# Five expert tiles of each expert layer computed inside the tail of the layer before it, with the tile table made in three pieces and a layer's weights loaded by SyncE

### What is the reference?

```python
def _L0_ffn_ref(hidden_states, router_w, gate_w, up_w, down_w):
    ...
    route = jax.nn.sigmoid(x @ router_w)
    max_ind = jnp.argmax(route, axis=1)
    max_prob = jnp.take_along_axis(route, max_ind[:, None], axis=1)
    out = jnp.zeros_like(x)
    for e in range(num_experts):
        mask = (max_ind == e)[:, None]
        h = jax.nn.silu(x @ gate_w[e]) * (x @ up_w[e])
        out = out + jnp.where(mask, h @ down_w[e], 0.0)
    out = out * max_prob
    return out.reshape(hidden_shape)

x = L0_attn_a_u
x = x + _L0_attn_a_ref(_layernorm(x, axis=-1), ...)      # Mamba-2
x = x + _L0_ffn_ref(_layernorm(x, axis=-1), ...)
x = x + _L0_attn_b_ref(_layernorm(x, axis=-1), ...)      # Griffin
x = x + _L0_ffn_ref(_layernorm(x, axis=-1), ...)
```

### What does the change do?

Of the tokens of the first six slots (1536 tokens, 8 experts) at least five full tiles of 128 can be formed. Their part of the table (`dve_early`) is made in the last slot of Mamba and of Griffin, from counts of six slots, and the five tiles are computed there, between the last steps of that slot's router, in an order written out by hand for each engine. The rest of the table is made in three pieces (`dve_A`, `dve_B`, `dve_C`) between the tiles' operations. The `keep_busy` matmuls there and at the start of the expert phases are removed. The expert phase starts with tile 5, and its loop is the same for the remaining tiles. PSUM banks are now common to all phases, and the tile buffers share their memory with `xnT` of Mamba and eight buffers of Griffin. The Griffin weights are loaded from the SyncE queue, four pieces after each tile from tile 5 on, and the ScalarE pieces that scale them come two after each of the tiles 12 to 15. The operations of a tile (`pe_up`, `dve_h` and the like) are the old ones, now separate functions. Griffin's changes, cut here but for its `pe_end` and `dve_end`, mirror those of Mamba.

```diff
-PIECES = 3
+EARLY = 5
+EARLY_STS = NS - 2
...
+    def pe_counts(pe, s, wait_cum, wait_hot, hot):
+
+        if s == NS - 1:
+            pe.wait_ge(group_step, 1)
+        wait_cum(pe)
+        pe.matmul(cols, c["ones"][:, :], r["cum"][:, 0, :], start=True, stop=False)
+        wait_hot(pe)
+        pe.matmul(cols, c["ones"][:, :], hot[:, 0, :], start=False, stop=False)
+        pe.matmul(cols, c["ones"][:, :], hot[:, 1, :], start=False, stop=True).then_inc(counts_ps, 1)
...
+    def dve_early(v):
+
+        n = [0]
+        step = stepper(v, n)
         v.wait_ge(counts_ps, 1)
+        step(v.tensor_copy(so_far, cols))
+        step(v.tensor_tensor(early_over, wide(so_far, 2 * EARLY_STS),
+                             c["thresh"][:, 1:1 + 2 * EARLY_STS].unsqueeze(1).to_broadcast([P, E, 2 * EARLY_STS]), ALU.is_ge))
+        step(v.tensor_reduce(full, early_over, AX.X, ALU.add))
+        step(v.tensor_tensor_scan(full_ends, c["ones"][:, 0:E], full, 0.0, ALU.mult, ALU.add))
+        step(v.tensor_scalar(full_spare, full, -1.0, float(ROOM), ALU.mult, ALU.add))
+        step(v.tensor_tensor(early_past, c["tile_no"][:, 0:EARLY].unsqueeze(2).to_broadcast([P, EARLY, E]), rep(full_ends, EARLY),
+                             ALU.is_ge))
+        step(v.tensor_reduce(early_expert, early_past, AX.X, ALU.add))
+        step(v.tensor_tensor(early_past, early_past, rep(full_spare, EARLY), ALU.mult))
+        step(v.tensor_reduce(early_skip, early_past, AX.X, ALU.add))
+        step(v.tensor_tensor(early_row, early_skip, c["tile_no"][:, 0:EARLY], ALU.add))
+        step(v.tensor_scalar(rows[:, 0:EARLY], early_row, float(P), c["part"][:, :], ALU.mult, ALU.add))
...
+    def dve_A(v):
+        n = [EARLY_SIDE]
+        step = stepper(v, n)
+        v.wait_ge(counts_ps, 2)
+        step(v.tensor_copy(counts, cols))
+        step(v.tensor_tensor(over, wide(counts, NT), c["thresh"][:, :].unsqueeze(1).to_broadcast([P, E, NT]), ALU.is_gt))
+        step(v.tensor_reduce(need[:, :], over, AX.X, ALU.add))
...
+        step(v.tensor_tensor(spare[:, 0:E - 1], early[:, 1:E], need[:, 0:E - 1], ALU.subtract))
...
+    def dve_B(v):
+        n = [A]
+        step = stepper(v, n)
+        step(v.tensor_scalar(tile, c["tile_no"][:, 0:L], last, None, ALU.min))
+        step(v.tensor_tensor(past, tile.unsqueeze(2).to_broadcast([P, L, E]), rep(ends[:, :], L), ALU.is_ge))
...
+    def dve_C(v):
+        n = [B]
+        step = stepper(v, n)
+        step(v.tensor_scalar(spare[:, 0:E - 1], spare[:, 0:E - 1], float(ROOM), None, ALU.add))
...
+            if t == 0 and s == NS - 1:
+                pe_counts(pe, s - 2)
...
+            if (s, t) == (NS - 1, 1):
+                pe.wait_ge(sz_done, after(NT))
+                M["pe_x"](pe, 0)
+                G["table_made"](pe)
+                pe.wait_ge(xc_done, after(3 * NS))
+                first = M["pe_gate"](pe, 0)
             pe_ygT(pe, s, t)
+            if (s, t) == (NS - 1, 1):
+                pe.wait_ge(M_done, after(NT))
+                pe.wait_ge(bt_done, after(NT))
+                M["pe_gate_up"](pe, 0, first)
...
         def pe_end(pe):
             R1, R2, R3 = R["pe"]
-            spare = winT[:, 0, 0:512]
+            x, up, hT, down = (M["pe_" + n] for n in "x up hT down".split())
             R3(pe, NS - 2)
-            keep_busy(pe, 3, b[5], c, spare)
+            x(pe, 1)
+            pe.wait_ge(y2_done, after(NT))
+            hT(pe, 0)
+            up(pe, 1)
             R1(pe, NS - 1)
+            pe.wait_ge(S_done, after(NT + 1))
+            down(pe, 0)
             R2(pe, NS - 1)
-            keep_busy(pe, 2, b[5], c, spare)
+            x(pe, 2)
+            hT(pe, 1)
+            up(pe, 2)
+            pe_counts(pe, NS - 1)
             R3(pe, NS - 1)
-            pe_group(pe)
+            down(pe, 1)
+            x(pe, 3)
+            hT(pe, 2)
+            up(pe, 3)
+            down(pe, 2)
+            x(pe, 4)
+            hT(pe, 3)
+            up(pe, 4)
+            down(pe, 3)
 
 
         def act_setup(act):
...
         def act_end(act):
+            x, silu = M["act_x"], M["act_silu"]
+            silu(act, 0)
+            x(act, 1)
             R["act_rows"](act, NS - 1)
+            silu(act, 1)
             for piece in R["act"]:
                 piece(act, NS - 1)
+            for n in range(2, EARLY):
+                x(act, n)
+                silu(act, n)
...
+            if not ahead:
+                G["early"](v)
+                M["dve_pick"](v, 0)
+                M["dve_pick_again"](v, 0)
+                G["early_side"](v)
...
+            else:
+                M["dve_x"](v, 0)
             dve_y2(v, s, 1)
...
         def dve_end(v):
             R0, _, R2, R3 = R["dve"]
+            rows, h, y, hT = (M["dve_" + n] for n in "x h y hT".split())
+            dve_soft(v, 1)
+            rows(v, 1)
+            h(v, 0)
             dve_x(v, NS - 1, 1)
             R0(v, NS - 1)
             R3(v, NS - 2)
             R["dve_shift"](v, NS - 1)
-            dve_soft(v, 1)
-            for piece in (R2, R3):
-                piece(v, NS - 1)
-            dve_group(v)
+            hT(v, 0)
+            rows(v, 2)
+            h(v, 1)
+            y(v, 0)
+            hT(v, 1)
+            R2(v, NS - 1)
+            rows(v, 3)
+            h(v, 2)
+            R3(v, NS - 1)
+            G["A"](v)
+            hT(v, 2)
+            y(v, 1)
+            G["B"](v)
+            h(v, 3)
+            M["dve_norm"](v, 4)
+            G["C"](v)
+            M["dve_pick"](v, 5)
+            hT(v, 3)
+            y(v, 2)
+            h(v, 4)
 
...
+            if (s, t) == (NS - 1, 1):
+                g_.wait_ge(z_ps, after(NT))
+                M["pool_load"](g_, 0)
             pool_state(g_, s, t)
             pool_y(g_, s, t)
+            if (s, t) == (NS - 1, 1):
+                M["pool_load_again"](g_, 0)
+                M["pool_load"](g_, 1)
...
         def pool_end(g_):
             R0, R2, R3, R4 = R["pool"]
+            load, load_again, store = (M["pool_" + n] for n in "load load_again store".split())
             R2(g_, NS - 2)
+            load(g_, 2)
             R3(g_, NS - 2)
             R0(g_, NS - 1)
             pool_scatter(g_, NS - 2)
+            load(g_, 3)
+            load_again(g_, 1)
+            store(g_, 0)
             R4(g_, NS - 2)
-            for piece in (R2, R3, pool_scatter):
-                piece(g_, NS - 1)
+            R2(g_, NS - 1)
+            load(g_, 4)
+            pool_scatter(g_, NS - 1)
+            load_again(g_, 2)
+            store(g_, 1)
+            g_.wait_ge(r["scattered"]["ra_"], 32 * NS)
+            load(g_, 5)
+            load_again(g_, 3)
+            store(g_, 2)
 
         def sp_cs_out(sp, k):
 
...
-
-            @block.tensor
-            def _(pe):
-                for s in w["loaded"][1:]:
-                    pe.wait_ge(s, 16)
-                keep_busy(pe, 5, b[5], c, w["gate"][:, 0, 0, :])
-                pe_x(pe, 0)
-                tiles(pe, pe_up, pe_down)
...
+    with nc.Block() as block:
+
+        @block.tensor
+        def _(pe):
+            M["pe_x"](pe, EARLY)
+            M["pe_hT"](pe, EARLY - 1)
+            count = load_count(pe)
+            with pe.Fori(EARLY, count) as s:
+                pe_tile(pe, s)
+            M["pe_down"](pe, load_last(pe))
+
+        @block.scalar
...
+        def _(act):
+            M["act_x"](act, EARLY)
+            first = NT if scales else EARLY
+            for s in range(EARLY, first):
+                act_tile(act, s)
+                n = s - (NT - len(scales) // 2)
+                if n >= 0:
+                    for piece in scales[2 * n:2 * n + 2]:
+                        piece(act)
...
+        def _(sp):
+            if aside:
+                aside(sp)
+            for n, piece in enumerate(loads):
+                if n % 4 == 0:
+                    sp.wait_ge(xs_done, after(EARLY + 1 + n // 4))
+                piece(sp)
...
         def pe_end(pe):
+            R1, R2, R3 = R["pe"]
+            x, up, hT, down = (M["pe_" + n] for n in "x up hT down".split())
             pe_down(pe, NS - 1)
-            for piece in R["pe"]:
-                piece(pe, NS - 1, 1)
-            pe_group(pe)
+            G["table_made"](pe)
+            pe.wait_ge(S["m_done"], after(KU * NS))
+            up(pe, 0)
+            x(pe, 1)
+            R1(pe, NS - 1, 1)
+            hT(pe, 0)
+            second = M["pe_gate"](pe, 1)
+            R2(pe, NS - 1, 1)
+            M["pe_gate_up"](pe, 1, second)
+            x(pe, 2)
+            down(pe, 0)
+            hT(pe, 1)
+            pe_counts(pe, NS - 1)
+            R3(pe, NS - 1, 1)
+            up(pe, 2)
+            x(pe, 3)
+            down(pe, 1)
+            hT(pe, 2)
+            up(pe, 3)
+            x(pe, 4)
+            down(pe, 2)
+            hT(pe, 3)
+            up(pe, 4)
+            down(pe, 3)
 
...
         def dve_end(v):
```

(226 more changed lines are left out.)

303 lines of the change are left out of this document (130 added, 173 removed).

### What did one profiled run look like?

One profiled execution on the slowest core, in us unless ns is written; L12 is line 12 of the kernel. 1 busy time (PEld: TensorE's weight loads), 2 busy tenths in 40 slices (PEclk: granted clock), 3 DMA queues, 4 the chain that ended last, 5 costly groups with the idle time before them and its releaser, 6 DMA issues. The chain is left out here.

```text
span 890.0 us, 12853 instructions
## 1 busy us (share of the span) xinstructions
PE 755.0 (85%) x3222; PEld 548.8 (62%) x3223; DVE 454.6 (51%) x1221; ACT 361.0 (41%) x763; POOL 385.3 (43%) x560
## 2 busy tenths in 40 slices
PE   2589889989987698899958789999999875999994
PEld 2476666767755345456635578888888663566663
DVE  2824767787675522334424565567565533334442
ACT  1474577777773111112203566446654331111110
POOL 2123457666575246644434232443332212355443
PEclk9967999999998698989999999999999896999998
DMA  7491376795110025322222000000000001122221
GB/s 227 156 304 62 126 205 181 185 243 151 60 60 13 25 78 172 60 61 70 71 66 83 1 0 1 13 12 12 12 1 13 13 12 31 48 68 69 65 66 54
DMA packets 45469, 70.11 MB, mean 79 GB/s; under 512 B 7016, under 2 KB 33008, under 8 KB 45424
## 3 DMA queue, kind: packets, MB, share of 16 engines
q1 hardware_dynamic: 31696, 42.03, 16.2%
q0 software_dynamic: 9088, 25.44, 10.0%
q10 hardware_dynamic: 4640, 2.13, 0.9%
HBM read 42.71 MB, written 26.87 MB: 78 GB/s over the span
## 5 line engine op out<-in xcount | busy, mean ns | idle before, releaser
L1718 PE MATMUL gb<-g_x1nT,g_up_W 128*128 128x256 f32 x384 | 86.5, 382 | 6.0 <-ACT g_x1nT L1818 6.0
L1454 PE MATMUL f_b<-down,f_hT 128*128 x336 | 83.9, 394 | 4.6 <-DVE f_hT L1492 2.6
L1465 ACT ACTIVATE f_sg<-f_b 128x512 f32<-128x512 f32 x42 | 25.1, 597 | 150.2 <-PE f_b L1439 150.2
L1718 PEld LDWEIGHTS gb<-g_x1nT,g_up_W 128*128 128x128 f32 x384 | 71.7, 190 | 17.0 <-ACT g_x1nT L1818 5.7
L1439 PE MATMUL f_b<-gate,f_xT 128*128 x168 | 80.7, 603 | 1.7 <-ACT f_xT L1460 1.1
L1514 POOL DMA_INDIRECT f_xres<-slots_in,f_rows_now x42 | 40.6, 966 | 93.2 <-DVE f_y L1502 90.8
L1439 PE MATMUL f_b<-up,f_xT 128*128 x168 | 78.9, 592 | 0.0
L1454 PEld LDWEIGHTS f_b<-down,f_hT 128*128 128x128 f32 x336 | 62.7, 197 | 14.0 <-issue 6.6
L1488 DVE TENSOR_TENSOR f_h<-f_sg,f_b 128x512 f32<-128x512 f32 x42 | 28.9, 687 | 73.7 <-PE f_b L1439 63.4
L967 DVE SCALAR_TENSOR_TENSOR mb<-xpre,conv_w,mb 128x256 f32<-128x256 f32 x144 | 59.8, 482 | 6.9 <-ACT mb L773 6.7
L1508 POOL DMA_INDIRECT f_xin<-slots_in,f_rows_now x46 | 45.3, 984 | 38.9 <-DVE f_rows_now L1478 17.6
(11 more groups left out here) (346 smaller groups left out, 1618.2 us busy)
## 6 DMA issues: line engine op xcount, KB each, us to landing
slots_in<-zeros SPq DMA_DIRECT2D x16, 1040.0 KB, 9.7
down<-csd SPq DMA_DIRECT2D x16, 512.0 KB, 4.8
gate<-in_L_ffn_gate_w_dram SPq DMA_DIRECT2D x1, 4096.0 KB, 14.6
up<-in_L_ffn_up_w_dram SPq DMA_DIRECT2D x1, 4096.0 KB, 17.5
down<-in_L_ffn_down_w_dram SPq DMA_DIRECT2D x1, 3072.0 KB, 14.5
x<-in_L_attn_a_u_dram ACTq DMA_DIRECT2D x4, 512.0 KB, 6.4
x<-x SPq DMA_DIRECT2D x8, 256.0 KB, 3.9
g_up_W<-in_L_attn_b_up_W_dram POOLq DMA_DIRECT2D x2, 768.0 KB
```

Of the source, the lines that this page charges most:

```text
L1454: last = pe.matmul(b[4][:, 0:D], hT[:, k, :], w["down"][:, bass.ds(ex, 1), k, :].rearrange("p a f -> p (a f)"), start=(k == 0), stop=(k == ...
L1465: act.activation(sg[:, :], b[1][:, :], ACT.Silu).then_inc(sg_done, 1)
L1718: last = pe.matmul(up_banks[f % 3][:, half * ST:(half + 1) * ST], w[name][:, k, f * P:(f + 1) * P], x1nT[:, k, :], start=(k == 0), stop=(k ...
```

### How fast was the old version?

| | |
|---|---|
| median of 3 runs | 887.72 us (885.29 to 889.6) |
| the profiled execution | 891.71 us, span 890.0 us |
| mean granted TensorE clock | 0.928 of full speed |
| TensorE busy | 755.0 us (85%) |
| VectorE, ScalarE, GpSimd busy | 454.6, 361.0, 385.3 us |

### What was predicted before the run?

The prediction took TensorE to bound the expert phases; savings of 21 us in Mamba's tail, 14 in Griffin's and 4 from loads by SyncE sum to 39 us, giving 849 us, between 836 and 867.

### Did it help?

The kernel now needs 4.3% less time.

The changed kernel takes 851.64 us (median of 4 runs, 848.53 to 853.11) against 888.66 us before (median of 4 runs, 885.29 to 893.67): a ratio of 0.957, with a 95% interval of 0.952 to 0.963. That is 37 us less. The profiled executions, 891.71 and 851.42 us, have spans of 890.0 and 849.6 us, 40.4 us apart.

What follows compares the result with a forecast made beforehand.

Steps and rivals of the forecast that it cites:

- The term for Mamba's tail: Mamba's last product to tile 5: of 31.2 us that are no tiles, 10 stay, so 21 us are saved.
- the stop of about 6 us at tile 4: Within Mamba's 31.2 us without tiles: a stop laid to weight loads ahead of a gather in the GpSimd queue.
- the term for the loads: First expert phase: loads by SyncE spare most of the second stop, 3.41 us waiting plus lower-clock matmuls: 4 us saved.
- The term for Griffin's tail: Griffin's last product to tile 5: of 26.2 us that are no tiles, 12 stay, so 14 us are saved.
- The way to the other side: Both tails: late gather holds up router, tiles run singly, some 11 us each; about 893 us; chance of slower 0.04.

### Why the time fell by the forecast amount, and which step missed

**The main cause.** TensorE bounds the expert phases, and ahead of each it had some 25 us almost without work of its own: from the layer's last product to tile 0 it was 24.8 us in Mamba's tail and 26.2 us in Griffin's, in which the router's last step, the table of tiles and the first gather ran one behind the other. The change lets five of 21 tiles (5.85 us each) run in that time. The stretch from the last product of the layer to tile 5 fell from 60.5 to 33.2 us in Mamba and from 55.5 to 35.7 us in Griffin; five tiles alone take 29.3 us (in Mamba, tile 0's gate and up products stand ahead of the stretch). These two, less 5.2 us by which Mamba's last product ends later, are 41.9 of the 40.4 us by which the profiled spans differ; the other stretches cancel to within 1.5 us. With the same operations, but the router's last steps kept ahead of the tiles, the kernel took 875.3 us, 0.983 of before where the change is at 0.957: some 15 us of the gain stay and 22.6 us are lost, and the two stretches are 44.5 and 47.7 us. So the larger part comes from tile work inside the router's waits. What stays fits the table, the block's start and the first gather, which in that order still ran beside tile work; no run took these apart. With three tiles in place of five it took 867.5 us, 13.6 us more than the change, and TensorE waited 12.95 and 10.93 us for the next tile in place of 3.55 and 3.15.

**That it is neither the fillers nor cheaper tiles.** With only its filler matmuls (those that nobody reads) taken out, the kernel before took 893.3 us, a ratio of 1.001 (0.9995 to 1.002): they stood where TensorE waits anyway, and without them the first four gate products took 3.69 us in place of 1.98. A tile costs what it did: undisturbed, one gate product follows the other by 5.82 us, before (783.22 to 789.04 us) and after (339.27 to 345.09 us).

**The term for Mamba's tail: 21 us were forecast, 22.1 measured,** 27.3 in the stretch itself less the 5.2 us by which it begins later. The forecast took 10 us of that tail to stay without tile work. Tile 0's products stand ahead of Mamba's last one and were slow there (3.77 us for four gate products that take 1.88 at full clock, behind a wait of 2.18 us for the first gather). The earlier slots ended some 1.6 us later in this execution too: in the profiles of three variants of the changed kernel that keep these products ahead (loads put back, router ahead of the tiles, three tiles), Mamba's last product ends at 295.0 to 295.5 us, not at 298.00, so about half of the 5.2 us need not belong to the change. The term also holds the stop of about 6 us at tile 4, which did not vanish altogether: the weight loads that stood around it now all fall into the next stretch, as the term for the loads shows.

**The term for Griffin's tail was too small: 14 us were forecast, 19.8 measured.** The forecast left 12 us of the tail without tile work, since the last rows reach the router only after Griffin's last product. Only 6.4 us stayed (35.7 - 29.3): tile 0's gate product follows that product at once, and the router's first transposes, behind it, wait 0.49 us for their rows where they waited 4.03. TensorE, before and after:

```profile
731.79 1.11 PE L215 MATMUL gb<-ident,rg_xs 128*128 128x128 f32 x4 [4.03 <-DVE rg_xs L277]
...
710.19 0.65 PE L219 MATMUL b<-ident,rg_xs 128*128 128x128 f32 x4 [0.49 <-DVE rg_xs L281]
```

**The step that failed: loading by SyncE.** With the Griffin weights loaded from SyncE's queue and not from GpSimd's, most of a stop inside the first expert phase (3.41 us of waiting and slow matmuls behind it) was to be spared, 4 us. The stretch from tile 5's gate product to that phase's last product became longer instead, 108.2 us after 105.7; 2.3 us of it are tile 5's gate and up products at the lower clock. In the second expert phase, which loads no weights, the same stretch takes 96.8 us before and 98.5 after: what comes with the loads costs 8.9 us before and 9.7 after.

That stop is gone, but by these lines the issuing of the loads was not its main cause. GpSimd, then VectorE, kernel before:

```profile
321.08 0.81 POOL L2150 DMA_DIRECT2D g_left_W<-in_L_attn_b_left_W_dram  x1
...
374.40 0.19 POOL L1604 TENSOR_TENSOR g_tap_b<-g_conv_w,g_right_b 128x2 f32<-128x2 f32 x1 [3.12 <-DMA g_down_b<-in_L_attn_b_down_b_dram]
...
376.51 1.08 POOL L1508 DMA_INDIRECT f_xin<-slots_in,f_rows_now  x1 [1.24 <-issue]
...
379.51 0.41 DVE L1473 TENSOR_SCALAR f_xs<-f_xin 128x256 f32<-128x256 f32 x1 [5.33 <-DMA f_xin<-slots_in,f_rows_now]
```

GpSimd waits 3.12 us for the last load to land, ahead of four small operations on the loaded weights, and a tile's gather stands behind these. The change also puts these four operations behind GpSimd's step of tile 13 and not of tile 6, where they wait for no load (they start at 395.35 us). With the loads alone put back on the GpSimd queue they stay there, and up to the wait ahead of the last down product, 1.29 us in every kernel here, that stretch has no stop above 0.9 us.

A smaller stop, 0.81 and 0.85 us at 401 to 403 us, is left behind these operations. The largest new one lies in the transfers. The queue of SyncE and the timeline of VectorE, kernel after:

```profile
337.65 0.38 SPq L2443 DMA_DIRECT2D g_left_W<-in_L_attn_b_left_W_dram  x1
...
341.15 0.90 SPq L2443 DMA_DIRECT2D g_down_W<-in_L_attn_b_down_W_dram  x1
...
348.91 0.15 DVE L1655 CAST token<-shared 128x1 uint32<-128x1 f32 x1 [5.32 <-DMA x<-shared,token]
...
350.10 0.41 DVE L1625 TENSOR_SCALAR shared<-shared 128x256 f32<-128x256 f32 x1
```

All eight weight matrices leave SyncE within 4.4 us, in spite of the pacing by tiles, and behind them VectorE waits 5.32 us for a tile's scatter to land; the next tile's rows stand behind that on VectorE, and TensorE stops for 1.88 us and goes on at a lower clock (a granted 0.76 from 349 to 356 us). The scatter was issued at 341.96 us and VectorE goes on about 7 us later, with the 16 DMA engines busy for 0.99 of the time from 342 to 349 us; in the second expert phase from tile 5 on, with no weights under way, the median scatter took 2.6 us. The weights no longer hold up GpSimd's queue, but they still delay its transfers. The Trainium skill says why that need not surprise (DMA: Bandwidth & Descriptors, "Issuing engines are not separate DMA queues"): transfers run on the same 16 DMA engines and interleave, whichever engine started them. The trace agrees, with those 5.32 us. With the loads alone put back on the GpSimd queue the kernel took 855.9 us, 0.961 of before (0.958 to 0.964) against 0.957 (0.952 to 0.963): at most a few microseconds, of which the runs can't say that they are there. Before, the loads began at 321.08 us, during the first tiles, and part of their cost lay in Mamba's tail; now they all come behind tile 5. So that tail and the loads are best read as one sum: 25 us were forecast and 19.6 measured (22.1 less 2.5).

**The way to the other side,** tiles that run one at a time at 11 us each (a figure that no run shows), did not come about: in Mamba's tail the gate products start at 289.7, 299.2, 306.9, 314.3 and 320.5 us, with the router's products between them.

**The total** was near the forecast (851.6 us for 849) in part by luck: Griffin's tail gave 6 us more and the loads 6 us less than their terms, and the two errors cancel.

**What bounds Mamba's tail now.** TensorE ends its work on the five tiles in this block at 325.89 us and GpSimd its last indirect DMA at 325.94; VectorE goes on in the next block at 328.97. VectorE, then GpSimd, kernel after:

```profile
328.97 0.41 DVE L1625 TENSOR_SCALAR shared<-shared 128x256 f32<-128x256 f32 x1 [4.03 <-PEq L1459]
...
324.95 0.99 POOL L1674 DMA_INDIRECT x<-shared,token  x1 [0.30 <-issue]
```

The wait thus stands at the boundary of the blocks. Whether a sixth tile ahead of it would pay was not tried.

### What carries over to other kernels?

Where a loop can't start until a table is complete, look for the part of the table that is certain early, and give the bounding engine that work, placed between the latency-bound steps and not behind them: here the order alone was worth 22.6 of some 38 us. Size such a move from the stretch between the last product ahead and the first round that was not moved, in the timeline of the bounding engine, and follow the chain to its end: table, every DMA in the queue ahead of the next round, and the block's boundary. Moving loads to another engine's queue frees the queue, not the transfers; ask whether the issue or the landing is what is waited for, and what else in that queue waits for the landing.

### What did the runs show of the hardware that was not expected?

At the boundary between two blocks, VectorE went on no earlier than some 3 us behind GpSimd's last indirect DMA. In the changed kernel it is 3.03 us (325.94 to 328.97, and 736.50 to 739.53 in Griffin's tail); with three tiles in place of five, where TensorE and VectorE had ended earlier, 2.77 and 2.79 us. Before, VectorE's own last operation came later and it went on 0.55 us after that (309.95 to 310.50) in Mamba's tail and 0.54 us in Griffin's; behind GpSimd's last indirect DMA that is 3.02 us (from 307.48) and 3.42 us. This is read from the order in time; no run took the DMA away, so that the DMA is the cause isn't shown.

TensorE's clock fell behind single waits of some 3 us. In the changed kernel the granted clock is 1.00 from 320 to 326 us; behind the wait of 3.55 us ahead of tile 5 it is 0.50 from 329 to 335 us, and the four gate products took 3.77 us, twice the 1.88 of full clock. The Trainium skill (TensorE: Matmul & The Clock Gate, "What's actually happening") gives the two levels as 1.2 and 2.4 GHz; the factor of two agrees. In the kernel before, a wait of 2.67 us at 338.72 us, behind 19 us of products almost without a stop (a granted 1.00 from 318 to 337 us), had eight down products of 3.77 us behind it where 1.89 is usual (a granted 0.53 from 341 to 346 us).
